# Preactivated 3x3 convolution: the positive share of seven sets through ScalarE and an accumulating transfer

**Profiler page.** One profiled execution on the slowest core, in us unless ns is written; L12 is line 12 of the kernel. 1 busy time (PEld: TensorE's weight loads), 2 busy tenths in 40 slices (PEclk: granted clock), 3 DMA queues, 4 the chain that ended last, 5 costly groups with the idle time before them and its releaser, 6 DMA issues.

```text
span 113.2 us, 2106 instructions; the slowest of 8 cores (110.9 to 113.2 us)
## 1 busy us (share of the span) xinstructions
PE 89.6 (79%) x650; PEld 63.5 (56%) x650; DVE 92.6 (82%) x122; ACT 70.9 (63%) x106; POOL 57.5 (51%) x50
## 2 busy tenths in 40 slices
PE   0000682933999999999999999999799999999970
PEld 0000662512674886668488658848684775757650
DVE  2317699799944599879999997999998899999792
ACT  0006704388356997899849789995957982934030
POOL 6509084899099101099697019999301400870700
PEclk9999998595579999999999999999999999999999
DMA  2869999992000200430042033004303300033074
GB/s 37 206 185 324 316 319 337 313 337 106 6 0 0 104 0 0 177 116 0 0 182 101 0 131 152 6 3 182 110 0 155 121 8 0 6 155 128 0 298 168
DMA packets 4618, 13.56 MB, mean 120 GB/s; under 512 B 1024, under 2 KB 1792, under 8 KB 4224
## 3 DMA queue, kind: packets, MB, share of 16 engines
q1 hardware_dynamic: 4032, 13.44, 34.1%
q10 hardware_dynamic: 576, 0.00, 0.3%
HBM read 7.01 MB, written 6.42 MB: 119 GB/s over the span
## 4 chain that ended last, share of the span: by engine, by line
PE 50%; DVE 13%; POOL 11%; issue 10%; DMA 9%; ACT 3%; SPq 1%; ACTq 0%; DVEq 0%; POOLq 0%
PE rows L868 26%; PE rows L912 12%; PE mid L899 12%; DMA xt<-in_x 9%; POOL pairs L388 4%; POOL pairs L385 3%; POOL rest L306 2%; DVE rest L748 2%; DVE wclip L727 2%; DVE shift L619 2%; ACT xn L482 2%; POOL scale L393 1%; DVE xn L625 1%; DVE stats L695 1%; DVE xt L796 1%
## 5 line engine op out<-in xcount | busy, mean ns | idle before, releaser
L868 PE MATMUL rows<-head,wT 128*128 128x280 f16 (+2 forms) x144 | 37.2, 295 | 4.8 <-DVE rest L748 3.8
L868 PE MATMUL rows<-rest,wT 128*128 128x280 f16 (+2 forms) x144 | 37.1, 295 | 0.0
L912 PE MATMUL rows<-phead,wF 128*128 128x280 f16 (+1 forms) x96 | 21.6, 272 | 0.0
L912 PE MATMUL rows<-prest,wF 128*128 128x280 f16 (+1 forms) x96 | 21.6, 272 | 0.0
L385 POOL TENSOR_TENSOR pairs<-xt 128x1008 f32<-128x1008 f32 x8 | 19.2, 2406 | 3.5 <-DMA xt<-in_x 3.5
L868 PEld LDWEIGHTS rows<-head,wT 128*128 128x128 f16 x144 | 14.6, 102 | 10.1 <-issue 5.8
L645 DVE SCALAR_TENSOR_TENSOR prest<-pairs,scale,phead 128x2016 f16<-128x2016 f32 x8 | 19.1, 2387 | 0.2 <-DVE ybias L759 0.2
L899 PE MATMUL mid<-phead,wF 128*128 128x504 f16 x48 | 18.1, 377 | 0.2 <-issue 0.2
L899 PE MATMUL mid<-prest,wF 128*128 128x504 f16 x48 | 18.1, 377 | 0.0
L500 ACT ACTIVATE phead<-pairs,scale 128x2016 f16<-128x2016 f32 x8 | 15.7, 1969 | 2.8 <-DVE pairs L638 2.8
L868 PEld LDWEIGHTS rows<-rest,wT 128*128 128x128 f16 x144 | 14.5, 101 | 4.2
(11 more groups left out here) (98 smaller groups left out, 135.0 us busy)
## 6 DMA issues: line engine op xcount, KB each, us to landing
xt<-in_x SPq DMA_DIRECT2D x3, 1568.0 KB, 16.4
out<-xt SPq DMA_DIRECT2D x7, 504.0 KB, 2.9
out<-xt SPq DMA_DIRECT2D x7, 280.0 KB, 2.3
xt<-in_x SPq DMA_DIRECT2D x3, 392.0 KB, 8.7
wraw<-in_L_conv_w SPq DMA_DIRECT2D x2, 288.0 KB, 4.3
out<-xt SPq DMA_DIRECT2D x2, 252.0 KB, 2.5
xt<-in_x SPq DMA_DIRECT2D x2, 196.0 KB, 9.4
out<-xt SPq DMA_DIRECT2D x1, 196.0 KB, 2.2
```

Source lines behind the costliest of these rows:

```text
L868: ins = pe.matmul(rows[u % 2][:, b, 0:r1 * W - r0 * W], wT[:, tap, :], part[:, e % 2, r0 + dy:r1 + dy, dx:dx + W], start=(tap == 0 and par ...
L912: ins = pe.matmul(to, wF[:, dx, m, :], part[:, 2 * p0 + odd:2 * p1 + odd - 1:2, dx:dx + W], start=(dx == 0 and n == 0), stop=(dx == 2 and ...
```

**Timings so far.**

- time, median of 3 runs: 113.67 us (113.5 to 124.71)
- the profiled execution: span 113.2 us on its slowest core; the cores lie between 110.9 and 113.2 us
- TensorE busy: 89.6 us, 79% of the span
- DVE busy: 92.6 us, 82%
- ScalarE busy: 70.9 us, 63%
- GpSimd busy: 57.5 us, 51%
- chain of waits, by engine: PE 50%, DVE 13%, POOL 11%, issue 10%, DMA 9%, ACT 3%
- DVE's positive share (L681): 12 operations, 11.2 us
- GpSimd's addition (L398): 2 operations, 5.5 us

**Computes.**

```python
def _L0_conv_ref(x, w, gamma, beta, mean, var):
    fact = gamma * rsqrt(var + EPS)
    ws = w * fact[:, None, None, None]
    delta = max(abs(ws), axis=(1, 2, 3)) / 127          # per output channel
    wq = clip(round(ws / delta), -128, 127) * delta
    y = conv3x3(x, wq, padding=1)                       # 128 -> 128 channels, 56 x 56
    bias = beta - mean * fact
    y = y + (round(bias / delta) * delta)[None, :, None, None]
    return where(y >= 0, y, 0.125 * y)

x = x + _L0_conv_ref(group_norm(x, 32 groups), w, gamma, beta, mean, var)   # x: (32, 128, 56, 56) f32
```

**Change tried.** Sets 0 to 6 (all but the last) go one way: ScalarE writes `Relu` of the unit's PSUM tile into a `positive` buffer of its own for each set, and GpSimd issues a transfer from `positive` to `xt` that adds. The store of the unit waits for that transfer's semaphore; TensorE may overwrite the PSUM tile once ScalarE has read it. Before, sets 0 to 4 had their positive share added by DVE straight from PSUM, and sets 5 and 6 by a GpSimd addition. Set 7 stays with DVE, as do all edges. The place in each engine's program is that of `positive_part` and `add_positive` for every such set: in ScalarE's pass of unit u after `set_head(u + 2)` and ahead of `sums`.

```diff
--- before.py
+++ after.py
@@ -35,7 +35,7 @@
 RING = 4
 
 
-POOL_SETS = (5, 6)
+DMA_SETS = (0, 1, 2, 3, 4, 5, 6)
 
 
 def conv_block(nc, x, w, gamma, beta, mean, var, out):
@@ -131,7 +131,7 @@
         phead = sb("phead", [P, RING, SETROWS, WP], F16)
         prest = sb("prest", [P, RING, SETROWS, WP], F16)
         form1 = sb("form1", [P, 2, PAIRS, W])
-        positive = sb("positive", [P, len(POOL_SETS), SROWS * W])
+        positive = sb("positive", [P, len(DMA_SETS), SROWS * W])
         mix = sb("mix", [P, 2, SROWS * W])
         unused = sb("unused", [P, HW])
 
@@ -239,7 +239,7 @@
         edge_out = sem("edge_out")
         set_out = sem("set_out")
         relu_ok = sem("relu_ok")
-        pool_out = sem("pool_out")
+        dma_added = [sem(f"dma_added{k}") for k in DMA_SETS]
         late_joined = sem("late_joined")
         late_sloped = sem("late_sloped")
         late_out = sem("late_out")
@@ -306,17 +306,17 @@
             eng.tensor_tensor(edge_words(rest, u), xn[:, e % 2, :].rearrange("p (r w) -> p r w", w=W),
                               edge_words(head, u), ALU.subtract).then_inc(rest_ok, 1)
 
-        def by_pool(u):
-            return is_set(u) and set_no(u) in POOL_SETS
+        def by_dma(u):
+            return is_set(u) and set_no(u) in DMA_SETS
 
         def unit_finished(eng, u):
 
             if is_edge(u):
                 eng.wait_ge(edge_out, edge_no(u) + 1)
-            elif by_pool(u):
-                eng.wait_ge(pool_out, POOL_SETS.index(set_no(u)) + 1)
+            elif by_dma(u):
+                eng.wait_ge(dma_added[DMA_SETS.index(set_no(u))], 16)
             else:
-                eng.wait_ge(set_out, len([k for k in range(set_no(u) + 1) if k not in POOL_SETS]))
+                eng.wait_ge(set_out, len([k for k in range(set_no(u) + 1) if k not in DMA_SETS]))
 
         @block.sync
         def _(sp):
@@ -394,9 +394,11 @@
 
             def add_positive(u):
                 k = set_no(u)
-                gp.wait_ge(relu_ok, POOL_SETS.index(k) + 1)
-                gp.tensor_tensor(unit_pixels(u), unit_pixels(u), positive[:, POOL_SETS.index(k), :].rearrange("p (b n) -> p b n", b=BANKS),
-                                 ALU.add).then_inc(pool_out, 1)
+                gp.wait_ge(relu_ok, DMA_SETS.index(k) + 1)
+                i, _ = UNITS[u]
+                lo, hi = rows_of(u)
+                gp.dma_start(xt[:, i, lo * W:hi * W], positive[:, DMA_SETS.index(k), :],
+                             accum_op=ALU.add).then_inc(dma_added[DMA_SETS.index(k)], 16)
 
             differences(1)
             group_scale(0)
@@ -411,7 +413,7 @@
                 for v in range(6, U):
                     if is_set(v) and differences_unit(v) == u:
                         differences(v)
-                if by_pool(u - 1):
+                if by_dma(u - 1):
                     add_positive(u - 1)
 
         @block.scalar
@@ -486,7 +488,7 @@
                 k = set_no(u)
 
                 act.wait_ge(sloped, u + 1)
-                act.activation(positive[:, POOL_SETS.index(k), :].rearrange("p (b n) -> p b n", b=BANKS), unit_psum(u),
+                act.activation(positive[:, DMA_SETS.index(k), :].rearrange("p (b n) -> p b n", b=BANKS), unit_psum(u),
                                ACT.Relu).then_inc(relu_ok, 1)
 
             def set_head(u):
@@ -768,7 +770,7 @@
                 for v in range(4, U):
                     if is_set(v) and sums_unit(v) == u:
                         pair_sums(v)
-                if not by_pool(u - 1):
+                if not by_dma(u - 1):
                     add_relu(u - 1)
                 if is_set(u):
                     mix_half(u, 0)
@@ -842,8 +844,8 @@
             def rows_free(u):
 
                 if u >= 2:
-                    if by_pool(u - 2):
-                        pe.wait_ge(relu_ok, POOL_SETS.index(set_no(u - 2)) + 1)
+                    if by_dma(u - 2):
+                        pe.wait_ge(relu_ok, DMA_SETS.index(set_no(u - 2)) + 1)
                     else:
                         unit_finished(pe, u - 2)
 
```

**Forecast.** TensorE was taken to bound the kernel from about 44 to 90 us. 1.5 for image 1 plus 2.7 + 2.5 for each of images 2 and 3 made 11.9, on 113.7 about 125; predicted 124.5 us, range 119 to 129.5.

**Effect.** Run time went up by 12.3%.

| | before | after |
|---|---|---|
| time, median | 113.87 us | 128.22 us |
| ratio of the times | | 1.123 (95% interval 1.118 to 1.128) |
| the profiled execution | span 113.2 us | time 127.93 us, span 126.4 us |
| DVE busy | 92.6 us | 86.2 us |
| ScalarE busy | 70.9 us | 75.5 us |

A forecast was written before the change was run, and what follows sets the result against it.

The forecast's parts named there:

- main mechanism: ScalarE's program order, passes of units 4 and 8: the Relu, needing DVE's slope step, delays the next image's sums 5.2 us.
- largest term: Units 6 and 10, behind the late sums and affine step, begin 2.7 us late, in each of images 2 and 3.
- The term for the end: Last image: its final accumulating transfer may cost up to 1 us, or nothing.
- the one for image 1: Pass of unit 2: Relu ahead of the variance, 1.3 us, and transfer issue ahead of the scale, guessed 0.5; summed as 1.5.
- one of the terms behind it: Behind late units 6 and 10: Relu, transfer issue and DVE's stacked work make about 2.5 us each.
- The Relu and the transfer's issue ahead of the statistics: Passes of units 2, 6, 10: Relu delays the variance 1.3 us, GpSimd's issue delays the scale a guessed 0.5 us.
- The forecast's stacking: Behind late unit 6 or 10, DVE's mixing, join and rest stack up first, making the loss about 2.5 us.
- Images 2 and 3: Each loses 2.7 us at unit 6 or 10 and 2.5 us behind it.
- The strongest way to the other side: DVE runs ahead, slope steps come a microsecond or two earlier, gaps close, kernel stays at 114.5 us; within 2%: 0.07.
- The clock: TensorE: gaps of this length could lower its clock, so the range reaches higher than the sum; no size given.

**Why the prediction was right, and which of its terms were off.**

The forecast was 124.5 us (119 to 129.5), a chance of 0.90 of slower; 128.22 us was measured. It held in its main mechanism, and its largest term was measured well. The term for the end was mis-sized, the one for image 1 was small, and one of the terms behind it came out right for a wrong reason. The sum itself, 113.7 + 11.9, is 125.6 and not "about 125", and the forecast of 124.5 lies below it without a reason given.

**The main cause: the next image's sums stand behind the new Relu, and so behind DVE's slope step.** ScalarE runs its program in order. Its program is a pass for each of TensorE's 16 units, four to an image, so that units 4, 8 and 12 open images 1, 2 and 3. In the passes of units 4 and 8 the Relu of unit 3 or 7 was put ahead of the next image's sums, and it needs DVE's slope step. The forecast was that the sums would start 6.4 us behind unit 4's start, that the affine step and the edge's normalised rows would slide behind them, and that TensorE would begin unit 6 2.7 us late. ScalarE then waited 3.87 us, the sums started 6.4 us behind unit 4, TensorE waited 2.93 us, and unit 6 began 12.95 us behind unit 4 instead of 9.89. Setting the Relu behind the sums, with all else kept, took the kernel from 128.2 to 123.4 us and the stretch from unit 4 to unit 12 from 50.95 to 45.8. The kernel before with nothing but that wait added took 119.98 us, against 114.23; the stretch grew by 4.6 us on the core whose clock stayed full and by up to 6.8 where it fell.

**The Relu and the transfer's issue ahead of the statistics.** Behind units 2, 6 and 10 the forecast put the Relu ahead of the variance, and GpSimd's issue, guessed at 0.5 us, ahead of the scale. The issue took 0.85 to 1.02 us; with the scale computed first the kernel went from 123.4 to 120.2 us. Image 1, for which 1.5 us was forecast (the two steps named, 1.3 and 0.5, would have made 1.8), lost 2.0: without transfers the loss is 1.0, which leaves 1.0 for the Relu, and the issue costs as much again. The guess was half of what was measured.

Behind units 6 and 10 the forecast raised this to 2.5 us, because a late unit would let DVE's work stack up. The lost time is there, 2.5 us from unit 6 to unit 8, but the reason is not. With the Relu behind the sums unit 6 was on time and the same 2.5 us were lost (12.55 us from unit 6 to unit 8, 12.53 in the changed kernel, 10.04 before). With the scale ahead of the transfer's issue it was 11.50, and with no transfers, unit 6 late again, 11.46. So the issue costs about 1.05 us there, about 1.45 is left for the Relu, and lateness costs nothing. Behind unit 10 the loss was 2.6 us, and 2.2 with the Relu behind the sums, so lateness can have made 0.4 at most. The forecast's stacking stood in for an issue guessed too short and a Relu that cost a little more, which was luck. What is left between unit 4 and unit 12 after both reorderings (43.7 against 40.4 us) is 3.3 us. I put it down to the Relus that still stand ahead of the affine and variance steps; no run took those away alone.

**Images 2 and 3.** For the stretch in which they are prepared, unit 4 to unit 12, 10.4 us were forecast (twice 2.7 and twice 2.5) and 10.5 measured: 5.55 to unit 8 and 4.99 from there, where 5.2 was forecast for each.

**The term that was mis-sized: the end.** The prediction gave the last accumulating transfer "up to 1 us, or nothing", and the sum took nothing. It cost 1.7 us, 24.69 against 22.97 from unit 12's start to the end. The Relu of unit 13 is ready 14.1 us behind the start of unit 12, as before. GpSimd's addition finished the unit 16.6 us behind that start; the transfer landed 19.1 us behind it. SyncE issues the stores in order: the held one left at 120.81 us, and the first of the last set, ready at about 120.1, at 121.24 behind it. Reckoned from unit 12's start, that one left 1.1 us later than before and the very last store 0.4 us later (21.4 against 20.9); the rest of the 1.7 us is the last store's landing, 3.0 us after issue instead of 1.7, with the held store of 504 KB issued 2.3 us ahead of it. On all eight cores the last two stores took 2.7 to 3.4 us to land, before 1.6 to 2.2. Without transfers the tail was 22.92 us. The forecast counted how late the transfer would land, and not the stores behind it, in SyncE's order and on the DMA engines. That the held store is what slows their landing was not tested apart.

**What the rivals were worth.** The strongest way to the other side, that DVE would run ahead with its additions gone, did not come: DVE gave up 6.4 us of work and waited 19.1 us for ScalarE's affine steps, where it had waited 3.3. Transfers as the main cause are out: without any the kernel took 125.1 us, and added to the kernel before they cost 0.9 us in the middle. Their issue and their landing are worth about 5 us in two places, 3.2 ahead of the scale and 1.7 in the tail; taking them out of the changed kernel gained only 3.1 us (128.2 to 125.1), because there the clock's slow units came to light. More work on ScalarE by itself is out as the main cause too, since a reordering with the same work gained 8.0 us.

**The clock.** The prediction said that waits of this length could lower TensorE's clock. They did: after waits of 2.9 us unit 6 of the changed kernel took 6.15 us on six of the eight cores, and unit 10 took 5.75 to 6.16 us on seven and 7.33 on one, instead of 4.50, there with a granted clock of 0.60 on average, between the levels 1.2 and 2.4 GHz. But it cost the changed kernel almost nothing: from unit 4 to unit 8 it was 25.47 to 25.51 us on the cores with a full clock in unit 6 and on those with a lowered one, and the unit of 7.33 us cost 0.2. What ended last there was ScalarE's and GpSimd's chain, and the slower unit lay beside it. It became visible once that chain was made shorter: without transfers, unit 4 to unit 8 took 24.42 us on cores with the full clock (and where unit 6 took about 6 us) and 25.66 on a core where unit 6 ran in 7.33. The Trainium skill, "TensorE: Matmul & The Clock Gate", Part 1, has the throttled clock as the default state that activity releases; by that rule the trace agrees, as each slow unit follows a wait. Not every such wait is followed by one: on two cores unit 6 kept its 4.50 us after 2.9 us.

The three stretches together make 2.0 + 10.5 + 1.7 = 14.2 us. That this is so near the difference of 14.35 in the times is in part chance: in the profiled executions unit 0 ended 1.0 us earlier after the change, and the one of the kernel before was itself a little slower than the median.

**What to carry to other kernels.**

Before work is moved to an engine with idle time, write down what the new instruction waits for and which instructions stand behind it in that engine's program. The idle time before was ScalarE's lead over DVE, and a wait for DVE placed ahead of the sums turned that lead into a stall of 3.87 us in a ring that reached TensorE. Fill the wait (sums first, then Relu: 4.8 us), issue a transfer behind what others wait for (3.2 us), and look at the last transfer and at the stores in line behind it (1.7 us). Together these account for most of the 14.35 us; some 3.3 us between units 4 and 12 stayed after both reorderings, and what takes them was argued and not tested.

Relieving DVE, the busiest engine by its share, bought nothing: between units 4 and 12 TensorE's products had followed each other almost without a gap (its waits for the edges' rest were 1.0 us in all), so DVE's additions were not what it waited for.

**What the runs showed of the hardware.**

An accumulating transfer of 504 KB from SBUF to SBUF took 4.4 to 5.2 us from issue to landing and held GpSimd 0.85 to 1.02 us; GpSimd's own addition of the same elements took 3.17 and 2.31 us before. As a stand-in for it on the path of the last set, the transfer is the slower one. The Trainium skill, "DMA: Bandwidth & Descriptors", Anatomy of one DMA — SWDGE (gpsimd) path, has a plain fit of 2.0 us and the bytes over 436 GB/s; by it the estimate would be 2.0 + 1.2 = 3.2 us, and the measurement of 4.5 decides.

TensorE's clock fell after a wait of only 2.08 us, and not on every core: with one wait added to the kernel before, unit 6 took 6.15 us on six cores and 4.50 on two, after waits of 2.04 to 2.08 us on all eight.
